# Stage handovers of a two-layer vision tower: row loads and sends moved ahead, one-hot share for one group, PE turns, one meeting

## The edit

It touches all three stages: (1) the barrier after the first stage goes, and POOL clears that stage's semaphores inside the second; (2) `EARLY`, the tiles that take the last expert's share on the chip, goes from 4 to 2, and tiles 2 and 3 are loaded by the third stage, in a load of their own; (3) SP issues six row loads ahead of the last group's stores; ACT waits for the stores only at its first output; (4) the last group's routing logits get products of their own, ahead of the shared expert's; (5) two POOL sends and DVE's placing move a group earlier, and DVE's last remainders wait for all sends; (6) the first tile past the last owner no longer counts as the opening of an expert; (7) `keep_turning`, transposes whose result nobody reads, is put into PE's idle stretches.

```diff
-        end_stage(nc, const)
+        spent, const.semaphores = const.semaphores, []
...
+                    if not attend:
+                        keep_turning(nc, pS[1], const, 22)
+                        pe.wait_ge(ln0_rstd, 1)
+                        keep_turning(nc, pS[1], const, 5)
...
+                    if not front:
+                        keep_turning(nc, pS[1], const, 18)
+                        pe.wait_ge(ln1_rstd, NG)
+                        keep_turning(nc, pS[1], const, 8)
...
             nc.gpsimd.memset(note[:, :], 0.0).then_inc(gather_out, 1)
+            nc.clear_and_free_semaphores(spent)
...
             find_tokens(0)
+            keep_turning(nc, pY[0], const, 11)
+            pe.wait_ge(gather_out, 1)
+            keep_turning(nc, pY[0], const, 11)
...
-                    if isinstance(e, int) and e == LAST_E and j in (3, 5):
+                    if isinstance(e, int) and e == LAST_E and j == 3:
                         pe.wait_ge(chose_made, 2)
-                        chose_turned((j - 3) // 2)
+                        chose_turned(0)
...
-    EARLY = 4
+    EARLY = 2
...
+    apart = lambda t: t == NG - 1
+    logits = pF1[0:R, 0:2 * NE].rearrange("p (t e) -> p t e", t=2)
...
-    NHERE = NIN // 2
+    NHERE = 10
...
+    NEARLY = 6
...
-            for n, (t0, t1) in enumerate(((4, 8), (8, NT))):
+            for n, (t0, t1) in enumerate(((EARLY, 4), (4, 8), (8, NT))):
...
-            for g in range(NG):
+
+            def keep(g):
+
                 sp.wait_ge(h4_made, g + 1)
...
+            def rows(n):
+
                 i = n % NIN
...
+            for g in range(NG - 1):
+                keep(g)
+            sp.wait_ge(tables_made, 1)
+            sp.wait_ge(sent, 16 * (TOPK * NT - NFLY))
+            for i in range(NFLY):
+                sp.wait_ge(lane[i], 16)
+            for n in range(NEARLY):
+                rows(n)
+            keep(NG - 1)
+            sp.dma_start(out_rows[WHOLE * R:TOK, :], h_late[0:LAST, WHOLE - EARLY, :]).then_inc(h4_kept, 16)
+            for n in range(NEARLY, NTILE):
+                rows(n)
...
             mm.then_inc(m_made, 1)
+            keep_turning(nc, pAB[:, 0, :], const, 4)
+            pe.wait_ge(ln2_rstd, 1)
+            keep_turning(nc, pAB[:, 0, :], const, 5)
+            pe.wait_ge(xn_made, 1)
+            keep_turning(nc, pAB[:, 0, :], const, 2)
...
                     pe.wait_ge(x3T_out, t + 1)
+                    if apart(t):
+                        for tile in range(2):
+                            for k in range(2):
+                                mm = nc.tensor.matmul(logits[:, tile, :], x3T[:, k, tile * R:(tile + 1) * R],
+                                                      ready.w_in[:, k, 2 * FS:2 * FS + NE], start=(k == 0),
+                                                      stop=(k == 1))
+                        mm.then_inc(lg_done, 1)
+                        prefixes(d)
+                        prefixes(t)
                     pe.wait_ge(h4_made, t)
+                    width = 2 * FS if apart(t) else 2 * FS + NE
...
             groups(pe, step)
+            keep_turning(nc, pS, const, 4)
+            for e in (NE - 3, NE - 2, NE - 1):
+                pe.wait_ge(experts.gu_low, e)
+                keep_turning(nc, pS, const, 6)
...
                 act.wait_ge(d_done, n + 1)
+                if n == 0:
+                    act.wait_ge(h4_kept, 16 * N_KEPT)
...
+            nc.scalar.activation(note[:, 1:2], const.ident[0:1, 0:1], ACT.Silu)
             act.wait_ge(tables_made, 1)
-            act.wait_ge(h4_kept, 16 * N_KEPT)
...
-                send(q, 0, 0)
-                send(q, 0, 1)
-                if g < NG:
+                if g <= NG:
+                    send(q, 0, 0)
+                    send(q, 0, 1)
                     send(q, 1, 0)
+                if g == NG:
+                    send(q, 1, 1)
...
-            for n in range(NG - 2, NG):
+            for n in range(NG - 3, NG):
                 for tile in range(2):
                     for k in range(TOPK):
                         send(n, tile, k)
+            nc.gpsimd.memset(note[:, 0:1], 0.0).then_inc(sends_out, 1)
...
                 if g == NG + 1:
                     place_tokens(d)
+                    shared_added(d)
                     choose_first(t)
                     choose_second(t)
                     place_tokens(t)
                     tables()
                 if tail:
                     hidden_shared(t)
+                if g == NG:
+                    place_tokens(d)
                 if g == NG + 1:
+                    dve.wait_ge(sends_out, 1)
                     weight_rests(range(4, NE))
...
-                nc.vector.tensor_tensor(opens[:, :], iota_j[:, :], begin[:, :], ALU.is_equal)
+                chained(nc.vector.tensor_tensor(begun[:, :], iota_j[:, :], begin[:, :], ALU.is_equal))
+                nc.vector.scalar_tensor_tensor(opens[:, :], owner_f[:, :], float(NE), begun[:, :], ALU.is_lt, ALU.mult)
...
+def keep_turning(nc, bank, const, n):
+    for _ in range(n):
+        nc.tensor.transpose(bank[:, 0:P], const.ident[:, :], const.ident[:, :])
```

More of the change, by code:

```diff
@@ L70, in program @@
             ready.scratch(stage)
-            expert_choice(nc, stage, const, ready, route, choice, rows, scores, fc1s, b1s, fc2s, b2s, acc_rows, y_rows)
+            expert_choice(nc, stage, const, ready, route, choice, rows, spent, scores, fc1s, b1s, fc2s, b2s, acc_rows, y_rows)
         experts = ExpertWeights(nc, ctx, eWg, eWu, eWd)
@@ L900, in _, with expert_choice @@
             steps(dve, step)
-def expert_choice(nc, ctx, const, ready, route, choice, rows, scores, fc1s, b1s, fc2s, b2s, acc_rows, y_rows):
+def expert_choice(nc, ctx, const, ready, route, choice, rows, spent, scores, fc1s, b1s, fc2s, b2s, acc_rows, y_rows):
     sb = lambda n, s, d=F32: ctx.enter_context(nc.sbuf_tensor(n, s, d))
@@ L1325, in step @@
                         nc.scalar.activation(hT[0][:, j, :], h_whole[j % 2][:, :], ACT.Copy).then_inc(h_high, 1)
-                    if isinstance(e, int) and e == LAST_E and j in (4, 6):
+                    if isinstance(e, int) and e == LAST_E and j == 4:
                         for t in (j - 4, j - 3):
@@ L1868, in retain_and_choose @@
     base = sb("base", [P, NTILE])
+    begun = sb("begun", [P, NTILE])
     opens = sb("opens", [P, NTILE])
@@ L1890, in retain_and_choose @@
     rest_kept = {2: range(0, 3), 3: range(3, 4)}
+    apart = lambda t: t == NG - 1
+    logits = pF1[0:R, 0:2 * NE].rearrange("p (t e) -> p t e", t=2)
+    note = sb("note", [1, 2])
     gb_done, gb_out, wT_done, wT_out, m_made, m_copied = (
         sem(n) for n in ("gb_done", "gb_out", "wT_done", "wT_out", "m_made", "m_copied"))
-    h2_here = [sem(f"h2_here{i}") for i in range(2)]
+    h2_here = [sem(f"h2_here{i}") for i in range(3)]
     ln2_stat, ln2_var, ln2_eps, ln2_rstd, ln2_shift, xn_made = (
@@ L1907, in retain_and_choose @@
     x3T_done, x3T_out = sem("x3T_done"), sem("x3T_out")
+    lg_done, sgm_made, sends_out = sem("lg_done"), sem("sgm_made"), sem("sends_out")
     sh_done, sig_made, half_made, hid_s_made, hid_sT_done, hid_sT_out, dn_done, h4_made, h4_kept = (
@@ L2080, in step @@
                     pe.wait_ge(x3T_out, t + 1)
+                    if apart(t):
[7 more added lines that the diff above has]
+                        prefixes(t)
                     pe.wait_ge(h4_made, t)
+                    width = 2 * FS if apart(t) else 2 * FS + NE
                     for tile in range(2):
                         for k in range(2):
-                            mm = nc.tensor.matmul(pAB[0:R, tile, 0:2 * FS + NE], x3T[:, k, tile * R:(tile + 1) * R],
-                                                  ready.w_in[:, k, :], start=(k == 0), stop=(k == 1))
+                            mm = nc.tensor.matmul(pAB[0:R, tile, 0:width], x3T[:, k, tile * R:(tile + 1) * R],
+                                                  ready.w_in[:, k, 0:width], start=(k == 0), stop=(k == 1))
                     mm.then_inc(sh_done, 1)
+                if g == NG:
+                    prefixes(d)
                 if front:
@@ L2105, in step @@
                     mm.then_inc(wo_done, 1)
-                if g == NG + 1:
-                    prefixes(d)
-                    prefixes(t)
                 if tail:
@@ L2118, in step @@
                     down_shared(t)
-                if there(d) and g <= NG:
+                if there(d) and g < NG:
                     if attend:
@@ L2223, in step @@
                     out_of(flat(x3T), pT0[:, 0:2 * GT], ACT.Copy, x3T_done, x3T_out, t)
+                    if apart(t):
+                        act.wait_ge(lg_done, 1)
+                        nc.scalar.activation(sig[:, 2 * t:2 * t + 2, :], logits, ACT.Sigmoid).then_inc(sig_made, 1)
                 if back:
@@ L2233, in step @@
                     act.wait_ge(hid_sT_done, t)
```

(35 more changed lines are left out.)

## The program it belongs to

```python
h = tok(x)                                      # patches @ W + b, class token, positions
h = h + attention(layernorm(h))                 # 16 heads of 64, one shared k and v
z = layernorm(h)
# layer 0 experts: each of 8 experts chooses its 296 best tokens of z
vals, idx = top_k(softmax(z @ gate_w.T).T, 296)
y = gelu(ln(z[idx]) @ fc1[e] + b1[e]) @ fc2[e] + b2[e]
h = h + z.at[idx].add(y * vals)
# layer 1: gated retention (2 heads, group norm), then experts chosen by the token
h = h + retention(layernorm(h))
x3 = layernorm(h)
scores = sigmoid(x3 @ W_gate_router); sel = top_k(scores + expert_bias, 2); w = scores[sel] / sum(scores[sel])
shared = silu(x3 @ Wg_s) * (x3 @ Wu_s) @ Wd_s
out = h + shared + sum over e in sel of w[e] * (silu(x3 @ Wg[e]) * (x3 @ Wu[e]) @ Wd[e])
```

## Baseline

| what | before |
| --- | --- |
| median of three runs | 989.45 us |
| the profiled execution's own time | 993.05 us |
| its span | 991.3 us |
| mean granted clock of PE | 0.877 |
| PE busy | 819.1 us (83%) |
| DVE busy | 634.6 us (64%) |
| POOL busy | 429.9 us (43%) |
| ACT busy | 397.3 us (40%) |
| DMA written and read | 90 GB/s over the span |

### Profiler output for the unedited kernel

The page is one execution under the profiler, slowest core; times in us unless marked ns, Lnnn a source line. Parts: engine busy times, 40 slices in busy tenths (PEclk is TensorE's granted clock), DMA queues, the critical chain, the costliest instruction groups (busy, mean ns, idle before and its releaser), DMA issues. The chain is left out here.

```text
span 991.3 us, 18792 instructions
## 1 busy us (share of the span) xinstructions
PE 819.1 (83%) x5648; PEld 727.6 (73%) x5648; DVE 634.6 (64%) x1815; ACT 397.3 (40%) x975; POOL 429.9 (43%) x435
## 2 busy tenths in 40 slices
PE   4889999999999996423799999977799997399991
PEld 4778898888888985312789999946678874289990
DVE  3568887887678765387666666422589988745440
ACT  3333334433333332012455565613644442056660
POOL 2023233333332332283773433325357776626763
PEclk8889999999889987655799999967989999689996
DMA  5200644775360000162146441239001111257741
GB/s 178 81 29 9 174 129 108 191 190 148 82 177 10 20 11 19 29 233 85 27 113 188 127 111 26 23 72 235 1 21 56 51 55 47 78 131 131 111 57 15
DMA packets 75036, 88.62 MB, mean 89 GB/s; under 512 B 7893, under 2 KB 69245, under 8 KB 74959
## 3 DMA queue, kind: packets, MB, share of 16 engines
q1 hardware_dynamic: 62543, 72.87, 25.9%
q0 software_dynamic: 12416, 14.81, 8.9%
HBM read 45.06 MB, written 43.71 MB: 90 GB/s over the span
## 5 line engine op out<-in xcount | busy, mean ns | idle before, releaser
L675 POOL TENSOR_TENSOR shared<-shared,sinv 111x444 f32<-111x444 f32 x33 | 30.8, 932 | 157.1 <-DVE sinv L763 157.1
L2384 POOL DMA_INDIRECT out_dram<-r_h,r_x x36 | 55.7, 1548 | 32.5 <-DMA out_dram<-r_h,r_x 15.5
L1097 POOL DMA_INDIRECT acc_rows<-ow,to_scatter x24 | 37.9, 1580 | 59.6 <-DVE ow L1496 54.4
L402 PE MATMUL a_o<-PT,Vbd 74*128 74x296 f32 x132 | 52.2, 482 | 11.7 <-DVE OT_low L773 11.7
L1319 ACT ACTIVATE h_whole<-c_h,bT 128x296 f32<-128x296 f32 x64 | 32.6, 509 | 66.1 <-PE c_h L2655 63.2
L771 DVE CAST OT_high<-a_o 128x296 fp32r<-128x296 f32 x66 | 30.5, 461 | 33.2 <-PE a_o L402 33.0
L2307 POOL DMA_INDIRECT sent_rows<-r_x,r_slot x44 | 45.8, 1040 | 11.6 <-issue 11.2
L1074 POOL DMA_INDIRECT yg<-y_rows,to_gather x24 | 25.6, 1067 | 51.4 <-DVE to_gather L1468 33.7
L554 ACT ACTIVATE shared<-shared 111x444 f32<-111x444 f32 x33 | 19.0, 575 | 65.8 <-DVE shared L752 65.8
L1134 PE MATMUL c_w<-ident,fc_rows 128*128 128x128 f32 x256 | 44.3, 302 | 0.0
L574 ACT ACTIVATE PT<-a_pt 74x296 f32<-74x296 f32 x66 | 27.1, 410 | 41.1 <-PE a_pt L395 41.0
(11 more groups left out here) (403 smaller groups left out, 2747.4 us busy)
## 6 DMA issues: line engine op xcount, KB each, us to landing
sent_rows<-blank SPq DMA_DIRECT2D x12, 1855.0 KB, 12.5
fc_rows<-in_L_ffn_fc1s_dram SPq DMA_DIRECT2D x8, 1024.0 KB, 5.3
fc_rows<-in_L_ffn_fc2s_dram SPq DMA_DIRECT2D x8, 1024.0 KB, 7.3
x_in<-in_x_dram SPq DMA_DIRECT2D x10, 648.0 KB
r_x<-sent_rows SPq DMA_DIRECT2D x44, 132.5 KB, 2.3
y_rows<-shared SPq DMA_DIRECT2D x11, 198.0 KB, 2.1
acc_rows<-shared SPq DMA_DIRECT2D x11, 192.0 KB, 2.1
e_gu_low<-in_L_ffn_Wg_dram SPq DMA_DIRECT2D x2, 768.0 KB, 11.9
```

What stands on the lines that cost most here:

```text
L402: nc.tensor.matmul(pO[:, 0:NPAIR * S], Vbd[par][:, b, :], PT[b % 2][:, :], start=True, stop=True).then_inc(o_done, 1)
L675: nc.gpsimd.tensor_tensor(v, v, spread(sinv[:, j, :], S), ALU.mult).then_inc(s_prob, 1)
L1097: nc.gpsimd.indirect_dma_start(out=acc_rows[:, :], out_offset=bass.IndirectOffsetOnAxis(ap=to_scatter[par][0:n, j:j + 1], axis=0), in_=ow[ ...
L2384: nc.gpsimd.indirect_dma_start(out=out_rows[:, :], out_offset=bass.IndirectOffsetOnAxis(ap=xg[n % NIN][:, D:D + 1].bitcast(I32), axis=0), ...
```

## Timing with the edit

| what | before | after |
| --- | --- | --- |
| median of four runs of each on one chip | 988.37 us | 978.5 us |
| lowest and highest | 986.73, 994.34 us | 969.77, 980.11 us |
| the profiled execution's own time | 993.05 us | 977.71 us |
| its span | 991.3 us | 976.0 us |
| mean granted clock of PE | 0.877 | 0.898 |

What follows compares the result with a forecast made beforehand. No engine is full; handovers between stages and, in the last loop, POOL's chain of indirect scatters beside a busy PE order the work. Terms 6 + 3 + 7 + 2.5 + 1 = 19.5 us, from 989.45 us: 970 us, 961 to 981.

Steps and rivals of the forecast that it cites:

- Handover to the loop: Third stage into the expert loop: earlier sends and row loads give 5.5 us, a warmer PE 1 to 2 us.
- Start of the third stage: PE runs at half its clock in a chain with ACT and POOL; about 3 us if the turns (`keep_turning`) hold the clock.
- Second handover: End of the second stage: one group instead of two for the last expert's share, 5 us; dropped one-hot transposes, up to 1.
- has to land, so the stage begins near 659.5: End of the second stage: its last scatter starts at 655.15 and must land, limiting the halved share's gain to 5 us.
- The scatter that waits 2.39 us near the end: Near the end of the expert loop: a scatter may lose its wait for its predecessor, 2.5 us.
- One meeting and the early transposes: After the first stage: the single meeting and the turns (`keep_turning`) there give 1 us together.
- the threshold search that follows is DVE's and gains nothing: After the first stage's meeting: the threshold search is DVE's work and gains nothing.
- The way to slower that the prediction named: Expert loop: scatters stay bound, DVE's wait for sends pushes PE's start behind 869; ends at 1001 us; slower 0.03.
- The other part of that way: Same slower case: the turns (`keep_turning`) hold PE when real work is ready, helping give back the early gains.

## Afterwards

### Why the prediction was right, and where its sum was not

The prediction was 970 us (961 to 981) as the sum of five terms of 19.5 us; the kernel took 978.5 us against 988.37. That is 9.9 us, half of the sum, and in the upper part of the range. The two traces, by which the terms are measured below, lie 15.3 us apart.

**The main cause.** The largest part of the gain is the handover to the loop over row tiles: from the last reciprocal deviation on POOL to the first row load it takes 18.2 us instead of 25.2, which is 7.0 of the 15.3 us between the traces. Of these, 2.5 come from two sends that POOL makes earlier, 2.8 from sends that DVE's remainders no longer draw out, and 1.7 from row loads that go out ahead of the last stores. With SP's, ACT's, POOL's and DVE's old order put back there, and all the rest of the change kept, that stretch was 24.5 us again, where six kernels with the new order have 18.2 to 18.5, and the kernel took 984.45 us, 0.9898 of before (the changed kernel 0.9856; these two intervals overlap, so it is the stretch that shows it and not the time). The rest came out of the third stage's start (4.3 us, for a reason that stays open) and the handover into that stage (3.4 us).

**Why it is not more.** PE had a lead of 6.9 us when the first expert of the second stage was done, and 0.5 us one expert later. POOL makes a table of powers there in one operation of 18.74 us, the gathers of the third expert's rows stand behind it, and PE waits 5.58 us for them, with the clock at 0.66 in the ten us behind it. With half of the table made earlier, while POOL idled, the kernel took 971.11 us, 0.9774 of before (0.9744 to 0.9803), some 8 us less than the changed kernel. With the table split but without the transposes in the first two stages it took 979.86 us (0.9837), and without them and with the whole table 980.27 us (0.9833): most of the lead comes with those transposes (at the first gather the changed kernel and three others with them are 4.8 to 7.5 us ahead of before, the two without them 1.4 us ahead and 0.8 us behind, and one with them, in an execution of 992.01 us, 0.4 us behind), and in the times it shows only where POOL lets it through.

Term by term:

- *Handover to the loop, 7 us: 5.5 from sends and loads that come earlier, 1 to 2 from a warmer PE.* This held, in size and in mechanism. Counted from the last reciprocal deviation, PE's first row tile comes 4.6 us earlier (22.86 us instead of 27.42), and from there to the first scatter it takes 8.07 us instead of 10.3: 6.8 us together. A kernel without the transposes ahead of the loop has 10.3 us again in that second part, so the warmer PE is theirs. The way was as said: the last send fell from 2.63 to 0.94 us once DVE's remainders waited for the sends, and rose to 2.63 again when they did not. The section "SWDGE vs HWDGE vs iDMA" of the Trainium skill's "DMA: Bandwidth & Descriptors" bears on it: GpSimd writes the descriptors of its own transfers into SBUF state, and DVE locks it out of that state in its two-port mode. The two durations of the send agree with that; which mode DVE was in no run shows.
- *Start of the third stage, 3 us, if the transposes hold the clock.* The size was near, 4.3 us in the profiled run, but the reason is not secured. The changed kernel had the clock at 0.79 over the first 15.6 us and took 20.0 us to the first reciprocal deviation; two kernels with the very same transposes in that stage, but none in the first two, had 0.54 and 0.55 and took 23.2 and 23.0 us; one without this stage's had 0.56 and took 22.7 us, at a total of 979.04 us, no slower than the changed kernel. So that the term came out near is in part luck: this stage's transposes alone did not lift the clock. In the changed kernel and three more, which have every transpose, it rose each time, and whether that is chance the runs don't show. The Trainium skill says in "TensorE: Matmul & The Clock Gate", Part 1, "What's actually happening", that the number of products that run at the low clock differs between runs of the same kernel; no two traces here are of the same kernel, so this case can neither confirm it nor rule chance out.
- *Second handover, 5 us from half the share of the last expert and 1 us from transposes that fall away.* It gave 3.4 us: the transposes 1.3, the half share 2.0. The step that failed is that the last scatter "has to land, so the stage begins near 659.5", which put 4.35 us from that scatter's start to the next stage; it takes 7.2 us, because the landing is followed by a drain of POOL that the sum left out: it starts 3.2 us after the scatter did, when the program has waited for the landing, and lasts 3.75 us. The same drain stood in the trace of before, 3.99 us long, hidden behind DVE, which waited for the long share. And halving the work was not the only way: the share for two groups again, in the changed kernel, ran at full clock in 6.68 us instead of 11.74, POOL's drain was again what ended the stage, and the kernel took 976.34 us (0.9822), no slower.
- *The scatter that waits 2.39 us near the end, 2.5 us.* This was mis-sized. That scatter, the last but one, waits 0.44 us now, but scatters ahead of it wait 4.46 and 3.08 us in the same trace (2.93 and 3.14 before), so the chain as a whole, from first to last scatter, went from 105.3 to 104.6 us, and six other kernels with the same rule for which tile opens an expert had 104.0 to 106.6. Most of the wait went from one link of the chain to others; no run puts the old rule back.
- *One meeting and the early transposes, 1 us; "the threshold search that follows is DVE's and gains nothing".* 0.8 us of it arrived behind the seventh expert, so the figure came out by luck, and the reason was wrong. The search passed the lead on: 4.8 us at the first gather, and 6.9 us one expert later. It was lost behind POOL's table, an operation that the change doesn't touch and that the prediction left out. What the one meeting and the transposes are worth apart from each other no run shows.

The way to slower that the prediction named (the remainders' wait pushing PE's first tile behind 869) did not come: the remainders ended at 855.0 and PE's first tile started at 856.03. The other part of that way, transposes that hold PE when real work is ready, came in small: PE still works off a row of them in that 1 us, and in the kernel without them the tile starts 0.1 us after the remainders.

### What to carry to other kernels

A lead that an early stage gains is worth what the next slow operation on any other engine leaves of it, so follow the same event through both traces to the first place where the difference shrinks, and look there for an operation that nobody needs yet in front of one that somebody waits for. When a stage's end is shortened, ask for each engine when it could reach the meeting on its own: the second to last is the new end, and here it stood in the trace of before (POOL through at 662.5, behind DVE's 664.1). Orders of issue (loads ahead of stores, sends ahead of work that hinders them), tested together, gave 6 to 7 us in every trace that had them; dummy work meant to hold a clock did not pay by the times, unless the time that it won had a free way to the end.

### What was not expected of the hardware

- POOL's drain at the end of a block that issues indirect DMAs takes 3.75 to 3.99 us behind the second stage, and 7.2 us at the kernel's end, where it starts at about the same time as the last scatter; DVE's takes 17 to 24 ns and 0.45 us at the same two places. Counted from the start of the last scatter, POOL's drain is through after 6.9 us and 7.0 us in the kernel after, and after 7.3 and 7.1 us in the one before. The kernel's last one, in the trace after (duration in ns, start in us):

```profile
L1967 POOLq DRAIN  x1: 7235/7235/7235, 968.5 to 968.5; - x1
```

- A table of powers of 111x111 float32 elements takes POOL 18.1 to 18.7 us, and 9.1 to 9.3 us for half the columns (10.1 us in one trace), so it can be cut with little loss.
- The granted clock of the same products behind the same preceding work was 1.00 in one kernel and about 0.5 in two others (the one-hot products at the end of the second stage), and the cost of that was 5 us on one group of 24 products (6.68 against 11.74 us).
